# A fused two-layer transformer block: where a tile's int4 codes are loaded and converted, and where its first half unit is multiplied

## The chip, the cores and the metric

The kernel runs on 1 core of one Trainium2 chip. The metric is the device time of one execution in microseconds (us). The engines are TensorE (PE in the profile), VectorE (DVE), ScalarE (ACT), GpSimd (POOL) and SyncE (SP), whose queue issues every transfer of this program. Each engine works through its own instructions in order and waits on semaphores.

## What is computed

x has 8 sequences of 256 tokens with 512 features in float32. Four steps are added to it one after the other, each on a layer norm of x:

```python
x = x + _L0_attn_ref(_layernorm(x), wq, wk, wv, wo)        # 32 heads of 16, rotary, causal softmax
x = x + _L0_ffn_ref(_layernorm(x), gate_q, gate_s, up_q, up_s, down_q, down_s)
x = x + _L1_attn_ref(_layernorm(x), ...)                   # powers of a gate's logarithm, and a SwiGLU
x = x + _L1_ffn_ref(_layernorm(x), router_w, ...)          # top 2 of 8 low-rank experts
```

The change is in the second step and where the first one ends. The second step's weights are int4 codes q with a scale s for each output row and group of 128 inputs:

```python
W[o, i] = q[o, i] * s[o, i // 128]                         # I = 1792 hidden, H = 512
gate_score = silu(einsum('bsh,ih->bsi', x, Wg))
intermediate = gate_score * einsum('bsh,ih->bsi', x, Wu)
return einsum('bsi,hi->bsh', intermediate, Wd)
```

## The kernel before

**Precision.** Every float32 operand is split in a high part (the cast to the matmul's format) and a low part (what is left), and a product of two such operands is three matmuls (`three_pass`, lines 61 to 65). The codes are small integers and need no low part: a product with them is two matmuls.

**Attention** (`attention_phase`) runs one sequence after another. The order of its steps on each engine is written out by hand in lists. At the very end only the steps `at.0`, `o.0.0`, `o.0.1`, `at.1`, `o.1.0` and `o.1.1` of the last sequence are left: `at` turns the attention's output for one tile of 128 tokens by 4 transposes (line 586), ScalarE takes its high part ATH (line 356) and VectorE its low part ATL (line 452); `o` multiplies it with the output projection in 12 matmuls, and VectorE adds the result to X (line 459). Both token tiles use the same PSUM bank, number 7. After each step the engines call `beside(step)`, in which the next phase does its own preparations: the layer norm of the first 12 token tiles for the second step (`norm`, the transposes of `turn` at line 1314, `high`, `low`), and on ScalarE, after `end.at.0`, the conversion of tile 0's codes.

**The quantized layer** has 1792 / 128 = 14 tiles of hidden rows, in three groups (tiles 0 to 4, 5 to 8, 9 to 13), and four blocks of 512 tokens. A unit n is one tile for one block; the units run group by group, in a group block by block, in a block tile by tile: 56 units. The first units of the tiles (`FIRST0`) are 0 to 4, then 20 to 23, then 36 to 40. A unit has two halves, g = 0 (gate) and g = 1 (up). In each half TensorE makes 8 matmuls, two into each of the PSUM banks 0 to 3, one bank for each group of 128 inputs (lines 1441 and 1443). The banks leave PSUM with their scales: ScalarE takes two (`leave`, line 901), and VectorE adds the other two to them (line 1088). GpSimd adds the two sums (`total`, line 812), ScalarE does the SiLU (line 992), VectorE multiplies gate and up (`times_up`, line 1095), ScalarE takes the high part (`split`, line 908) and GpSimd the low part (`low`, line 816). From unit 3 on, TensorE does the down projection of the unit three back behind each half, in 6 matmuls (lines 63 to 65). The T buffers of these sums are used again after two units, so ScalarE's `leave` waits for what was done two units earlier.

**A tile's weights** come in three transfers from SP's queue: the gate and up codes into RGI (line 743), the down codes into RDI (line 747) and the down scales into SC (line 761), each with two buffers. The gate and up codes are converted to floats by ScalarE (`codes(i)`, line 882, in the unit ahead of the tile's first). Code and scale of the down projection are multiplied by VectorE in the tile's first unit (`down_scale`, line 1110), and a unit later ScalarE makes the high part (`down_high`, line 889) and VectorE the low part (`down_low`, line 1115). Semaphore s_q counts conversions, s_dl the low parts of down codes. SP's loop for tile i waits for s_q at i - 1, loads the codes of tile i, waits for s_dl at i - 1, and loads down codes and scales of tile i.

Beside all this, in units 2 and 3, VectorE takes the statistics of the last block (line 1062); GpSimd's `power(3)` in unit 4 (line 803) stands in front of its `low(2)`. VectorE adds finished blocks to X (`add`, line 1105) at the start and end of some units, among them 22, 23, 38 and 39.

Of the kernel before, what the change touches and what calls it, by code (L numbers as in the profile page):

```python
# [21 lines left out]
P = 128  # L22
D = 512
# [626 lines left out]
class TokenPhase:  # L650
# [87 lines left out]
    def sync(self, sp, attention):  # L738
        d = self.d
        attention.sync(sp)  # L740

        def gate_up(i, src, n):
            sp.dma_start((self.RGI if src is d["gu0"] else self.RG)[:, n % 2, :], src[i // 2, i % 2]
                         ).then_inc(self.s_rg[n % 2], 16)

        def down(i, src, n):
            sp.dma_start((self.RDI if src is d["d0"] else self.RD)[:, n % 2, :],
                         src[i // 2][:, i % 2 * D:(i % 2 + 1) * D]).then_inc(self.s_rd[n % 2], 16)

        for i in range(F0 // P):  # L750
            if i >= 2:
                sp.wait_ge(self.s_q, i - 1)
            gate_up(i, d["gu0"], i)
            if i == 0:
                sp.dma_start(self.sgu[:, :], d["sgu0"]).then_inc(self.s_cst, 16)
                sp.dma_start(self.disc[:, :], d["disc"].to_broadcast([P, G])).then_inc(self.s_cst, 16)
                sp.dma_start(self.point[:, :], d["point"]).then_inc(self.s_cst, 16)
            if i >= 2:
                sp.wait_ge(self.s_dl, i - 1)
            down(i, d["d0"], i)  # L760
            sp.dma_start(self.SC[:, i % 2, :], d["sd0"][i // 2:i // 2 + 1, i % 2 * D:(i % 2 + 1) * D].to_broadcast([P, D])
                         ).then_inc(self.s_sc[i % 2], 16)
        sp.dma_start(self.RA[:, :, :], d["ra"]).then_inc(self.s_ecst, 16)
        sp.dma_start(self.rb[:, :], d["rb"].to_broadcast([P, E8])).then_inc(self.s_ecst, 16)
        sp.dma_start(self.iota[:, :], d["iota"]).then_inc(self.s_ecst, 16)
        sp.wait_ge(self.s_q, 13)
        sp.dma_start(self.RG[:, 0, :], d["ug"]).then_inc(self.s_rg[0], 16)
        sp.wait_ge(self.s_q, 14)
        gate_up(0, d["gu1"], 15)
        sp.wait_ge(self.s_dl, 13)  # L770
        sp.dma_start(self.SC[:, 0, :], d["bm"]).then_inc(self.s_sc[0], 16)
        for m in range(G + 1):
            if m < 2:
                sp.wait_ge(self.s_dl, 13 + m)
            else:
                sp.wait_ge(self.s_fl, m - 1)
            sp.dma_start(self.RD[:, m % 2, :], d["fuse"][m]).then_inc(self.s_rd[m % 2], 16)
        for i in range(F1 // P):
            if i == 1:
                sp.wait_ge(self.s_ugl, 1)  # L780
            if i >= 2:
                sp.wait_ge(self.s_gul, i - 1)
            if i >= 1:
                gate_up(i, d["gu1"], 15 + i)
            if i < 2:
                sp.wait_ge(self.s_fl, 6 + i)
            else:
                sp.wait_ge(self.s_el, i - 1)
            down(i, d["d1"], 21 + i)
        for j in range(0, NT, 2):  # L790
            sp.wait_ge(self.s_y, j + 2)
            sp.dma_start(self.out[j:j + 2].rearrange("a p n -> p a n"), self.X[:, j:j + 2, :]).then_inc(self.s_st, 16)
        sp.wait_ge(self.s_st, 16 * NT // 2)
# [68 lines left out]
    def scalar(self, act, attention):  # L862
# [87 lines left out]
        def beside(step):  # L950
            if step in ("xt.0", "xt.1"):
                t = 2 * int(step[-1])
                norm(0, t)
                norm(0, t + 1)
            highs = ("score.15", "pv.4", "score.21", "score.23", "end", "end.at.0")
            norms = ("pv.3", "flip.18", "pv.5", "score.23")
            if step in highs:
                n = 2 * highs.index(step)
                high(n // 4, n % 4, 5)
                high(n // 4, n % 4 + 1, 6)  # L960
            if step in norms:
                n = 2 * norms.index(step)
                norm(n // 4 + 1, n % 4)
                norm(n // 4 + 1, n % 4 + 1)
            if step == "end.at.0":
                codes(0)
            if step == "end.at.1":
                act.wait_ge(self.s_cst, 48)
                nc.scalar.activation(self.cdis[:, :], self.disc[:, :], ACT.Exp, scale=-1.0).then_inc(self.s_cd, 1)

        attention.scalar(act, beside)
        for n in range(N0):
# [1 line left out]
            if n in NORM_AT:  # L974
                norm(*NORM_AT[n])
            for i in range(F0 // P):
                if FIRST0[i] - 1 == n and i > 0:
                    codes(i)
                if FIRST0[i] + 1 == n:
                    down_high(i)  # L980
# [73 lines left out]
    def vector(self, dve, attention):  # L1054
# [36 lines left out]
        def times_up(n):  # L1091
            dve.wait_ge(self.s_silu, n + 1)
            dve.wait_ge(self.s_sum, 2 * n + 2)
            t = self.T[:, (2 * n + 1) % 4, 0, :]
            nc.vector.tensor_tensor(t, t, self.T[:, 2 * n % 4, 0, :], ALU.mult).then_inc(self.s_h, 1)
# [96 lines left out]
        def beside(step):  # L1192
# [7 lines left out]
            if step in lows:  # L1200
                n = 2 * lows.index(step)
                low(n // 4, n % 4, 5)
                low(n // 4, n % 4 + 1, 6)

        attention.vector(dve, beside)
        dve.wait_ge(self.s_cst, 48)
        for n in range(N0):
            if n >= 4 and VISIT[n - 4][3]:
                add(n - 4, (2, 3))
            leave(n, 0)  # L1210
            if n >= 1:
                times_up(n - 1)
            leave(n, 1)
            if n in NORM_AT:
# [1 line left out]
            if n >= 3 and VISIT[n - 3][3]:  # L1216
                add(n - 3, (0, 1))
            for i in range(F0 // P):
                if FIRST0[i] == n:
                    down_scale(i)  # L1220
                if FIRST0[i] + 1 == n:
                    down_low(i)
# [84 lines left out]
    def tensor(self, pe, attention):  # L1307
# [110 lines left out]
        def beside(step):  # L1418
            turns = ("proj.1.0.0", "proj.1.1.1", "turn.1.0.1.1", "turn.1.1.1.1", "end", "end.at.0")
            if step in turns:  # L1420
                for n in (2 * turns.index(step), 2 * turns.index(step) + 1):
                    if n >= 2:
                        pe.wait_ge(self.s_xlo, n - 1)
                    turn(n // 4, n % 4, 5 + n % 2)

        attention.tensor(pe, beside)
        for n in range(N0):
            h, b, i = UNITS0[n]
            for g in range(2):
                m = 2 * n + g  # L1430
                if g == 0 and FIRST0[i] == n:
                    pe.wait_ge(self.s_q, i + 1)
                if g == 0 and h == 0 and i == 0:
                    pe.wait_ge(self.s_xlo, 4 * b + 4)
                for k in bank_order(m):
                    if g == 0 and k == 0 and n >= 1 and n - 1 in NORM_AT:
                        L, t = NORM_AT[n - 1]
                        pe.wait_ge(self.s_xlo, 4 * L + t + 1)
                    elif m >= 1:
                        left(m - 1, k)  # L1440
                    nc.tensor.matmul(PB[k][:, :], self.Q[i % 6][:, g, k, :], self.XTH[:, b, k, :],  # L1441
                                     start=True, stop=False)
                    nc.tensor.matmul(PB[k][:, :], self.Q[i % 6][:, g, k, :], self.XTL[:, b, k, :],  # L1443
                                     start=False, stop=True).then_inc(self.s_gu, 1)
                if g == 1 and n in NORM_AT:
                    left(m, 0)
                    turn(*NORM_AT[n], 0)
# [190 lines left out]
```

## Time and profile before

| | us |
|---|---|
| median of 3 runs | 1415.07 |
| lowest, highest | 1414.2, 1416.7 |
| the profiled execution | 1414.42 |
| its span in the profile | 1412.6 |
| quantized layer in it, first and last code conversion | 526.5, 810.3 |

The span is the time between the first and the last recorded instruction; 1.8 us of the execution lie around it. A row of the timeline gives the start in us, the duration, the engine, the line, the operation, what it writes and reads, and in brackets how long the engine was idle before it and what released it. Matmuls overlap: the distance between two starts is their cost, not their duration. The granted clock of TensorE is 1.00 at 2.4 GHz and 0.50 at 1.2 GHz.

### The profile page before, as it was taken

To read this page: it belongs to the slowest core of one execution; us is meant where nothing else is said; L and a number is where in the kernel's file an instruction comes from. 1 tells how busy PE (TensorE), PEld (TensorE's weight loads), DVE (VectorE), ACT (ScalarE), POOL (GpSimd) and SP (SyncE) were. 2 spreads that over 40 slices of the span, in tenths; PEclk is the share of its full clock that TensorE was granted. 3 is DMA by queue.
4 is the path that set the end of the run, shared out by engine and by line. 5 is a ranking of instruction groups with operands and counts; after the bars stand their busy time and mean duration, and the time that the engine had idled before them with its cause. 6 is when DMAs were issued, how large, how long until landed. Compare 5 with 4: busy or idle time off the path is not lost.

```text
span 1412.6 us, 22295 instructions
## 1 busy us (share of the span) xinstructions
PE 1335.7 (95%) x8176; PEld 1106.7 (78%) x8176; DVE 904.2 (64%) x1641; ACT 745.4 (53%) x1512; POOL 359.5 (25%) x262
## 2 busy tenths in 40 slices
PE   4999999999999977999899899999999999999996
PEld 3788888888888755788688687787888888888885
DVE  6888888887888885766766687766622222223445
ACT  4777686777767785655655666633221121123332
POOL 4010100001110104666666576621110030120000
PEclk9999999999999999999999999999999999999998
DMA  3300000000000012200210220010000020000001
GB/s 142 103 1 1 1 0 0 0 0 0 0 0 0 20 51 67 75 1 2 81 38 1 74 76 8 16 46 23 23 23 23 0 67 0 23 1 0 31 30 60
DMA packets 15495, 39.24 MB, mean 28 GB/s; under 512 B 2240, under 2 KB 2624, under 8 KB 14912
## 3 DMA queue, kind: packets, MB, share of 16 engines
q1 hardware_dynamic: 15424, 38.30, 8.2%
q8 instruction: 44, 0.72, 0.2%
q14 instruction: 27, 0.22, 0.1%
HBM read 34.10 MB, written 4.19 MB: 27 GB/s over the span
## 4 chain that ended last, share of the span: by engine, by line
PE 81%; DVE 11%; ACT 3%; issue 2%; DMA 2%; POOL 1%; SPq 0%; DVEq 0%; ACTq 0%; POOLq 0%
PE PB L63 17%; PE PB L65 17%; PE PB L64 17%; PE PB L1441 6%; PE PB L1443 6%; PE PB L550 5%; PE PB L513 2%; PE PB L565 2%; PE PB L538 2%; DVE tT L1088 1%; PE PB L1314 1%; DVE taKTT L423 1%; DVE anmx L431 1%; DMA tRGI<-in_gu 1%; DVE X L1105 1%
## 5 line engine op out<-in xcount | busy, mean ns | idle before, releaser
L1088 DVE SCALAR_TENSOR_TENSOR tT<-PB,tsgu,tT 128x512 f32<-128x512 f32 x224 | 157.8, 746 | 115.3 <-PE PB L1443 90.9
L812 POOL TENSOR_TENSOR tT<-tT 128x512 f32<-128x512 f32 x112 | 170.0, 1517 | 160.3 <-DVE tT L1088 160.3
L901 ACT ACTIVATE tT<-PB,tsgu 128x512 f32<-128x512 f32 x224 | 142.0, 686 | 114.6 <-PE PB L1443 107.5
L1441 PE MATMUL PB<-tXTH,tQ 128*128 128x512 f32 x448 | 179.2, 400 | 21.2 <-ACT tT L901 10.5
L341 ACT ACTIVATE taPR<-PB,anmx 128x128 f32<-128x128 f32 (+1 forms) x512 | 174.0, 429 | 35.8 <-DVE anmx L431 33.3
L1443 PE MATMUL PB<-tXTL,tQ 128*128 128x512 f32 x448 | 176.4, 394 | 0.0
L280 POOL TENSOR_TENSOR taRA<-taRA,taRB 128x512 f32<-128x512 f32 x32 | 44.9, 1404 | 391.0 <-DVE taRB L406 391.0
L1278 DVE TENSOR_TENSOR tHF<-PB,tSG 128x512 f32<-128x512 f32 x40 | 27.7, 692 | 180.8 <-PE PB L65 180.8
L431 DVE TENSOR_REDUCE anmx<-PB 128x2 f32<-128x512 f32 (+1 forms) x192 | 128.4, 684 | 16.3 <-PE PB L533 9.0
L63 PE MATMUL PB<-tXTH,tGUH 128*128 128x512 f32 x320 | 125.2, 391 | 0.0
L1441 PEld LDWEIGHTS PB<-tXTH,tQ 128*128 128x128 f32 x448 | 85.0, 190 | 51.0 <-DVE tT L1088 17.8
L65 PE MATMUL PB<-tXTH,tGUL 128*128 128x512 f32 x320 | 124.6, 389 | 0.0
L64 PE MATMUL PB<-tXTL,tGUH 128*128 128x512 f32 x320 | 124.5, 389 | 0.0
L550 PE MATMUL PB<-ident,taPR 128*128 128x128 f32 x768 | 115.7, 276 | 6.0 <-ACT taPR L341 3.1
L63 PE MATMUL PB<-taWH,taXTH 128*128 128x256 f32 x384 | 114.7, 299 | 1.5 <-DVE taXTL L385 1.2
L64 PE MATMUL PB<-taWL,taXTH 128*128 128x256 f32 x384 | 109.8, 286 | 0.0
L65 PE MATMUL PB<-taWH,taXTL 128*128 128x256 f32 x384 | 109.7, 286 | 0.0
L550 PEld LDWEIGHTS PB<-ident,taPR 128*128 128x128 f32 x768 | 85.8, 141 | 15.4 <-issue 8.5
L1443 PEld LDWEIGHTS PB<-tXTL,tQ 128*128 128x128 f32 x448 | 85.2, 190 | 16.1
L1026 ACT ACTIVATE tSG<-PB 128x512 f32<-128x512 f32 x40 | 23.9, 598 | 133.9 <-PE PB L65 133.8
L437 DVE COPY taPT<-PB 128x512 f32<-128x512 f32 x128 | 85.6, 685 | 9.5 <-PE PB L550 8.7
L824 POOL TENSOR_TENSOR tGUL<-tRG,tGUH 128x1024 fp32r<-128x1024 f32 x10 | 24.0, 2399 | 257.4 <-ACT tGUH L924 257.4
(171 smaller groups left out, 3190.3 us busy)
## 6 DMA issues: line engine op xcount, KB each, us to landing
tRGI<-in_gu SPq DMA_DIRECT2D x14, 512.0 KB, 4.9
tRG<-in_gu SPq DMA_DIRECT2D x10, 512.0 KB, 3.5
X<-in_x SPq DMA_DIRECT2D x8, 512.0 KB, 3.5
out<-X SPq DMA_DIRECT2D x8, 512.0 KB, 2.8
tRDI<-in_d SPq DMA_DIRECT2D x14, 256.0 KB, 2.7
tSC<-in_sd SPq DMA_DIRECT2D x14, 256.0 KB, 4.2
X<-in_wqkvo SPq DMA_DIRECT2D x3, 1024.0 KB, 7.4
tRD<-in_d SPq DMA_DIRECT2D x10, 256.0 KB, 3.2
```

The source lines that it names most:

```text
L63: nc.tensor.matmul(out, lhs[0], rhs[0], start=first, stop=False)
L64: nc.tensor.matmul(out, lhs[0], rhs[1], start=False, stop=False)
L65: return nc.tensor.matmul(out, lhs[1], rhs[0], start=False, stop=last)
L341: ins = nc.scalar.activation(PR[:, j, h * w:(h + 1) * w], SC[j][:, h * w:(h + 1) * w], ACT.Exp, bias=nmx[:, j, h:h + 1])
L431: nc.vector.tensor_reduce(nmx[:, j, 0:heads], SC[j][:, :].rearrange("p (h n) -> p h n", h=heads), axis=AXX, op=ALU.max, negate=True).then_ ...
L437: nc.vector.tensor_copy(PT[:, u % 2, 2 * j - 2:2 * j, P:384], TP[n % 2][:, :].rearrange("p (h n) -> p h n", h=2)).then_inc(tp_free[n % 2], 1)
L550: ins = nc.tensor.transpose(TP[n % 2][:, c * P:(c + 1) * P], PR[:, j, c * P:(c + 1) * P], ident[:, :])
L812: nc.gpsimd.tensor_tensor(t[:, 0, :], t[:, 0, :], t[:, 1, :], ALU.add).then_inc(self.s_sum, 1)
L901: nc.scalar.activation(self.T[:, m % 4, p, :], PB[k][:, :], ACT.Identity, scale=self.sgu[:, c:c + 1]).then_inc(self.s_ta, 1)
L1088: nc.vector.scalar_tensor_tensor(t, PB[k][:, :], self.sgu[:, c:c + 1], t, ALU.mult, ALU.add).then_inc(self.s_tv, 1)
L1441: nc.tensor.matmul(PB[k][:, :], self.Q[i % 6][:, g, k, :], self.XTH[:, b, k, :], start=True, stop=False)
L1443: nc.tensor.matmul(PB[k][:, :], self.Q[i % 6][:, g, k, :], self.XTL[:, b, k, :], start=False, stop=True).then_inc(self.s_gu, 1)
```

## The change

Four things are changed.

1. SP's loop loads the codes of tile i ahead of the down codes and scales of tile i - 1, instead of behind them. The waits keep their meaning for each transfer: codes of tile i wait until tile i - 2 is converted, down codes of tile i until the low part of tile i - 2 is made.
2. ScalarE converts tiles 0, 1 and 2 after `end`, `end.at.0` and `end.at.1`; before, tile 0 after `end.at.0`, and tiles 1 and 2 in units 0 and 1.
3. TensorE multiplies the first half of unit 0 after `end.at.1`, between the transposes of the second token tile and its output projection. VectorE's additions for this half (`leave(0, 0)`) stand there too, ahead of the last addition to X.
4. VectorE scales tile 0's down codes after `end.at.0`; before, at the end of unit 0.

```diff
-        for i in range(F0 // P):
-            if i >= 2:
-                sp.wait_ge(self.s_q, i - 1)
-            gate_up(i, d["gu0"], i)
+        for i in range(F0 // P + 1):
+            if i < F0 // P:
+                if i >= 2:
+                    sp.wait_ge(self.s_q, i - 1)
+                gate_up(i, d["gu0"], i)
...
-            if i >= 2:
-                sp.wait_ge(self.s_dl, i - 1)
-            down(i, d["d0"], i)
+            if i >= 1:
+                if i >= 3:
+                    sp.wait_ge(self.s_dl, i - 2)
+                down(i - 1, d["d0"], i - 1)
...
-            if step == "end.at.0":
-                codes(0)
+            ends = ("end", "end.at.0", "end.at.1")
+            if step in ends:
+                codes(ends.index(step))
...
-                if FIRST0[i] - 1 == n and i > 0:
+                if FIRST0[i] - 1 == n and i > 2:
                     codes(i)
...
+            if step == "end.at.0":
+                down_scale(0)
+            if step == "end.at.1":
+                dve.wait_ge(self.s_cst, 48)
+                leave(0, 0)
+
         attention.vector(dve, beside)
-        dve.wait_ge(self.s_cst, 48)
...
-            leave(n, 0)
             if n >= 1:
+                leave(n, 0)
                 times_up(n - 1)
...
-                if FIRST0[i] == n:
+                if FIRST0[i] == n and i > 0:
                     down_scale(i)
...
+            if step == "end.at.1":
+                coded(0, 0)
+
+        def coded(n, g):
...
         attention.tensor(pe, beside)
         for n in range(N0):
-            h, b, i = UNITS0[n]
             for g in range(2):
                 m = 2 * n + g
...
+                if m > 0:
+                    coded(n, g)
```

`coded(n, g)` holds the lines of the loop that it replaces: its waits and the 8 matmuls of a half unit.

On SP's queue, from the first transfer of the quantized layer on: tRGI are a tile's codes, tRDI its down codes, tSC its down scales, t_q and t_dl the semaphores s_q and s_dl. Before:

```order
L743 DMA tRGI<-in_gu 128x1024 [waits fr_full1]
L755 DMA tsgu<-in_sgu 128x112
L756 DMA tdisc<-in_disc 128x6
L757 DMA tpoint<-in_point 128x1
L747 DMA tRDI<-in_d 128x512
L761 DMA tSC<-in_sd 128x512
L743 DMA tRGI<-in_gu 128x1024
L747 DMA tRDI<-in_d 128x512
L761 DMA tSC<-in_sd 128x512
L743 DMA tRGI<-in_gu 128x1024 [waits t_q]
L747 DMA tRDI<-in_d 128x512 [waits t_dl]
```

And now:

```order
L743 DMA tRGI<-in_gu 128x1024 [waits fr_full1]
L756 DMA tsgu<-in_sgu 128x112
L757 DMA tdisc<-in_disc 128x6
L758 DMA tpoint<-in_point 128x1
L743 DMA tRGI<-in_gu 128x1024
L747 DMA tRDI<-in_d 128x512
L763 DMA tSC<-in_sd 128x512
L743 DMA tRGI<-in_gu 128x1024 [waits t_q]
L747 DMA tRDI<-in_d 128x512
L763 DMA tSC<-in_sd 128x512
L743 DMA tRGI<-in_gu 128x1024 [waits t_q]
L747 DMA tRDI<-in_d 128x512 [waits t_dl]
```

Tile 1's codes have moved ahead of tile 0's down codes, tile 2's ahead of tile 1's, and so on to the last.

On ScalarE at the end of attention: taATH is ATH, tXTH the high part of the normed and turned tokens, tQ a tile's converted codes, tT the evicted sums. Before:

```order
L875 CAST tXTH<-PB 128x4x128 x2
L356 CAST taATH<-PB 128x512
L875 CAST tXTH<-PB 128x4x128 x2
L882 CAST tQ_51<-tRGI 128x1024
L356 CAST taATH<-PB 128x512
L969 ACTIVATE tcdis<-tdisc 128x6
L901 ACTIVATE tT<-PB,tsgu 128x512 x2
L882 CAST tQ_52<-tRGI 128x1024
L901 ACTIVATE tT<-PB,tsgu 128x512 x2
```

And now:

```order
L877 CAST tXTH<-PB 128x4x128 x2
L884 CAST tQ_51<-tRGI 128x1024
L356 CAST taATH<-PB 128x512
L877 CAST tXTH<-PB 128x4x128 x2
L884 CAST tQ_52<-tRGI 128x1024
L356 CAST taATH<-PB 128x512
L884 CAST tQ_53<-tRGI 128x1024
L972 ACTIVATE tcdis<-tdisc 128x6
L903 ACTIVATE tT<-PB,tsgu 128x512 x4
```

All three conversions stand ahead of the first eviction, the first of them ahead of the first ATH.

On VectorE at the same place: taATL is ATL, and tSC<-tRDI,tSC the scaling of tile 0's down codes. Before:

```order
L452 TENSOR_TENSOR taATL<-PB,taATH 128x512
L1078 TENSOR_TENSOR tXTL<-PB,tXTH 128x4x128 x2
L459 TENSOR_TENSOR X<-X,PB 128x512
L452 TENSOR_TENSOR taATL<-PB,taATH 128x512
L459 TENSOR_TENSOR X<-X,PB 128x512
L1088 SCALAR_TENSOR_TENSOR tT<-PB,tsgu,tT 128x512 x4
L1110 TENSOR_TENSOR tSC<-tRDI,tSC 128x512
```

And now:

```order
L452 TENSOR_TENSOR taATL<-PB,taATH 128x512
L1081 TENSOR_TENSOR tXTL<-PB,tXTH 128x4x128 x2
L1113 TENSOR_TENSOR tSC<-tRDI,tSC 128x512
L459 TENSOR_TENSOR X<-X,PB 128x512
L452 TENSOR_TENSOR taATL<-PB,taATH 128x512
L1091 SCALAR_TENSOR_TENSOR tT<-PB,tsgu,tT 128x512 x2
L459 TENSOR_TENSOR X<-X,PB 128x512
```

The scaling and the first two of unit 0's additions have moved ahead of an addition to X each.

## Rows read from the trace of the kernel before

**Rows 1.** The page, part 1: busy time, share of the span, instructions.

```profile
PE 1335.7 (95%) x8176; PEld 1106.7 (78%) x8176; DVE 904.2 (64%) x1641; ACT 745.4 (53%) x1512; POOL 359.5 (25%) x262
```

**Rows 2.** Stretches: start:end, length, busy us and instructions per engine, clock, DMA share, GB/s.

```profile
701.30:704.30 3.00, 3.00 (x9) 2.15 (x8) 2.95 (x6) 1.01 (x2) 2.30 (x2) 0.50 0.27 111
720.00:775.00 55.00, 55.00 (x245) 45.54 (x244) 35.01 (x53) 31.00 (x52) 35.81 (x27) 1.00 0.00 0
```

**Rows 3.** Waits from 530 to 900: who for whom, total us, times, longest.

```profile
ACT tQ L882 <- DMA tRGI<-in_gu: 17.7, 5, 4.1
...
PE PB L1441 <- ACT tT L901: 10.5, 7, 4.0
```

**Rows 4.** Timeline of SP's queue: issues of the codes of tiles 3, 8, 12, 13.

```profile
546.75 0.43 SPq L743 DMA_DIRECT2D tRGI<-in_gu  x1
...
687.14 0.43 SPq L743 DMA_DIRECT2D tRGI<-in_gu  x1
...
795.07 0.43 SPq L743 DMA_DIRECT2D tRGI<-in_gu  x1
...
805.71 0.43 SPq L743 DMA_DIRECT2D tRGI<-in_gu  x1
```

**Rows 5.** Tiles tRGI (first row), tSC (others): ns min/median/max, first and last start.

```profile
DMA to landing us min/median/max: 3.4/4.9/6.7
...
L1110 DVE TENSOR_TENSOR tSC<-tRDI,tSC x14: 681/1774/1789, 539.5 to 819.7; 128x512 f32<-128x512 int32 x14
...
L1115 DVE TENSOR_TENSOR tDL<-tSC,tDH x14: 679/682/1792, 545.2 to 825.1; 128x512 fp32r<-128x512 f32 x14
...
DMA to landing us min/median/max: 3.2/4.2/5.9
```

**Rows 6.** Timeline of ScalarE: ATH, the conversions of tiles 0 and 3.

```profile
524.29 0.60 ACT L356 CAST taATH<-PB 128x512 fp32r<-128x512 f32 x1
...
526.48 1.05 ACT L882 CAST tQ<-tRGI 128x1024 fp32r<-128x1024 int32 x1
...
551.85 1.04 ACT L882 CAST tQ<-tRGI 128x1024 fp32r<-128x1024 int32 x1 [3.63 <-DMA tRGI<-in_gu]
```

**Rows 7.** Timeline of VectorE: ATL, and pairs of additions of units 2, 2, 3, 4.

```profile
525.16 0.68 DVE L452 TENSOR_TENSOR taATL<-PB,taATH 128x512 fp32r<-128x512 f32 x1
...
547.49 1.40 DVE L1088 SCALAR_TENSOR_TENSOR tT<-PB,tsgu,tT 128x512 f32<-128x512 f32 x2
...
553.59 1.41 DVE L1088 SCALAR_TENSOR_TENSOR tT<-PB,tsgu,tT 128x512 f32<-128x512 f32 x2 [4.10 <-ACT tT L901]
...
563.77 1.41 DVE L1088 SCALAR_TENSOR_TENSOR tT<-PB,tsgu,tT 128x512 f32<-128x512 f32 x2 [3.26 <-ACT tT L901]
...
573.31 1.41 DVE L1088 SCALAR_TENSOR_TENSOR tT<-PB,tsgu,tT 128x512 f32<-128x512 f32 x2 [2.03 <-ACT tT L901]
```

**Rows 8.** Timeline of TensorE: starts and waits at the places named.

```profile
531.75 0.50 PE L63 MATMUL PB<-taWH,taATH 128*128 128x512 f32 x1 [1.40 <-DVE taATL L452]
...
534.61 0.39 PE L1441 MATMUL PB<-tXTH,tQ 128*128 128x512 f32 x1
...
536.42 0.39 PE L1441 MATMUL PB<-tXTH,tQ 128*128 128x512 f32 x1
...
573.62 0.63 PE L1441 MATMUL PB<-tXTH,tQ 128*128 128x512 f32 x1
...
694.01 0.47 PE L1441 MATMUL PB<-tXTH,tQ 128*128 128x512 f32 x1 [1.63 <-ACT tT L901]
...
700.91 0.50 PE L1441 MATMUL PB<-tXTH,tQ 128*128 128x512 f32 x1 [2.26 <-DVE tT L1088]
...
801.55 0.47 PE L1441 MATMUL PB<-tXTH,tQ 128*128 128x512 f32 x1 [1.24 <-ACT tT L901]
...
808.44 0.50 PE L1441 MATMUL PB<-tXTH,tQ 128*128 128x512 f32 x1 [2.26 <-DVE tT L1088]
...
812.07 0.47 PE L1441 MATMUL PB<-tXTH,tQ 128*128 128x512 f32 x1 [0.85 <-ACT tT L901]
```

More of the change, by code:

```diff
@@ L757, in sync @@
                 sp.dma_start(self.point[:, :], d["point"]).then_inc(self.s_cst, 16)
-            if i >= 2:
-                sp.wait_ge(self.s_dl, i - 1)
-            down(i, d["d0"], i)
-            sp.dma_start(self.SC[:, i % 2, :], d["sd0"][i // 2:i // 2 + 1, i % 2 * D:(i % 2 + 1) * D].to_broadcast([P, D])
-                         ).then_inc(self.s_sc[i % 2], 16)
+            if i >= 1:
+                if i >= 3:
+                    sp.wait_ge(self.s_dl, i - 2)
+                down(i - 1, d["d0"], i - 1)
+                sp.dma_start(self.SC[:, (i - 1) % 2, :], d["sd0"][(i - 1) // 2:(i + 1) // 2, (i - 1) % 2 * D:((i - 1) % 2 + 1) * D
+                                                                  ].to_broadcast([P, D])).then_inc(self.s_sc[(i - 1) % 2], 16)
         sp.dma_start(self.RA[:, :, :], d["ra"]).then_inc(self.s_ecst, 16)
@@ L1424, in beside @@
                     turn(n // 4, n % 4, 5 + n % 2)
+            if step == "end.at.1":
+                coded(0, 0)
+        def coded(n, g):
+            h, b, i = UNITS0[n]
+            m = 2 * n + g
+            if g == 0 and FIRST0[i] == n:
+                pe.wait_ge(self.s_q, i + 1)
+            if g == 0 and h == 0 and i == 0:
+                pe.wait_ge(self.s_xlo, 4 * b + 4)
+            for k in bank_order(m):
+                if g == 0 and k == 0 and n >= 1 and n - 1 in NORM_AT:
+                    L, t = NORM_AT[n - 1]
+                    pe.wait_ge(self.s_xlo, 4 * L + t + 1)
+                elif m >= 1:
+                    left(m - 1, k)
+                nc.tensor.matmul(PB[k][:, :], self.Q[i % 6][:, g, k, :], self.XTH[:, b, k, :],
+                                 start=True, stop=False)
+                nc.tensor.matmul(PB[k][:, :], self.Q[i % 6][:, g, k, :], self.XTL[:, b, k, :],
+                                 start=False, stop=True).then_inc(self.s_gu, 1)
         attention.tensor(pe, beside)
         for n in range(N0):
-            h, b, i = UNITS0[n]
             for g in range(2):
                 m = 2 * n + g
[L1431 to L1444, printed above, removed]
+                if m > 0:
+                    coded(n, g)
                 if g == 1 and n in NORM_AT:
```

## The prediction, made before the changed kernel had run

> **What bounds the kernel now.** I read the page first: TensorE is busy 95% of the span [rows 1]. So time is to be had only where TensorE stands still or runs at half clock. A stretch in the middle of the quantized layer shows the full pace: 55.00 us busy of 55.00 [rows 2]. There and elsewhere one 128x512 matmul follows the next after 0.227 us (the two halves of unit 0, 8 matmuls each, began at 534.61 and 536.42 [rows 8]), so a half unit of 8 code matmuls and 6 of the down projection takes 14 x 0.227 = 3.17 us, a unit 6.35. The waits between 530 and 900 us say who breaks this pace: the conversion of the codes stood 17.7 us, 5 times, on the landing of the codes, and TensorE 10.5 us on ScalarE's evictions [rows 3]. These are one trouble: ScalarE works in order, so while it waits to convert tile i it evicts nothing, and VectorE and TensorE starve behind it.
>
> SP's queue shows why the codes are late. Tile 3's transfer was issued at 546.75, directly behind the down codes and scales of tile 2; in the later groups tile 8's at 687.14, tile 12's at 795.07 and tile 13's at 805.71 [rows 4]. None waited for its own buffer, which was free one conversion earlier, but for s_dl, the low part of the down codes two tiles back. A landing takes 3.4 to 6.7 us, 4.9 in the middle [rows 5]. Tile 3 was converted at 551.85 [rows 6], 5.1 us after its issue.
>
> **The change, part by part.** "Advance" is how much earlier than in the profiled run something starts. I play the queues forward with the spacings of the rows; times that stand in no row come from that.
>
> *1. The end of attention.* Converting tile 0 moves ahead of ScalarE's first ATH. It ran at 526.48 for 1.05 us, ATH at 524.29 [rows 6]. The next instruction can start 0.95 after it, so ATH slips to 525.24. VectorE's ATL began at 525.16, kept by its own queue [rows 7], so it slips only to about 525.85: the first output projection starts 0.7 later, and so does what hangs on it, up to the transposes of the second token tile, which now end at 531.1. Behind them TensorE had waited 1.40 us, until 531.75 [rows 8]. There the first half of unit 0 goes in: 8 x 0.227 = 1.8 us, 531.1 to 532.9, about as long as that wait with the delay. The 12 matmuls of the projection (2.7 us) end at 535.65, and the second half of unit 0 starts there instead of at 536.42: advance 0.75. The conversions of tiles 1 and 2 cost nothing in their new places, since ScalarE is idle around the second ATH until unit 0's first eviction; VectorE's scaling for tile 0 (0.68 us) lies in its wait for the projection. Tile 2's codes are issued when tile 0 is converted, at 525.3, and have landed by 532 even at 6.7 us.
>
> *2. Units 0 and 1.* ScalarE loses two conversions of 0.95 there; the table load in front of the first SiLU stays. VectorE's first pair of additions for unit 2 moves from 547.49 to 545.65: advance 1.85 [rows 7].
>
> *3. Units 2 to 4.* Tile 3's codes are issued at about 527.9, when tile 1 is converted, so nothing waits for them: ScalarE converts at 546.3 instead of 551.85 and evicts from 547.2, and VectorE's second pair of unit 2 starts at 547.95 instead of 553.59: advance 5.65. Tile 4's codes stand behind tile 2's down codes (s_dl reaches 1 at 543.9) and are issued at 544.85; with 5.1 us they land at 550 and are wanted at 552.2. Now another engine is late. Behind that pair VectorE has a low part (0.68), a down scaling, which mostly takes 1.77 [rows 5], and statistics (1.2), so its first pair of unit 3 is at 552.8. TensorE's last two banks wait for it, and the second pair of unit 3 starts at 554.7 instead of 563.77: advance 9.1 [rows 7]. From there the order is as before: VectorE's moments, GpSimd's power and low part, ScalarE's eviction, VectorE's second pair of unit 4 at 564.2 instead of 573.31, and TensorE begins unit 5 at 564.1 instead of 573.62, an advance of 9.5 [rows 7, 8]. **First group: 9.5 us.** Nothing later in it waits on a transfer, so it carries through.
>
> *4. The second group.* Tile 8's codes are issued at tile 6's conversion, near 676, instead of 687.14. The wait of 1.63 us at 694.01 goes. The wait of 2.26 at 700.91 is VectorE's [rows 8]: two additions to X, a low part, a scaling and two more additions to X lie between its pairs. Played from 690.6, when the banks are full, its pair for unit 23 is at 696.75 and TensorE may go on at 697.5, where it would at 696.3; so 1.1 of the 2.26 stay. Behind that wait the granted clock was 0.50, 1.2 of 2.4 GHz, through the 3.00 us shown, with TensorE busy in all of it [rows 2]: half of it was lost, 1.5 us, and 0.2 more at its flanks. With the shorter idle time ahead of it I count these 1.7 as gone. **1.63 + 1.16 + 1.7 = 4.5 us.**
>
> *5. The third group.* The same: 1.24 at 801.55 and 1.16 of the 2.26 at 808.44 go, and 0.85 at 812.07, where tile 13's codes came late [rows 8]; they are now issued near 795, ahead of their conversion at 804. The matmuls just behind a wait come 0.3 us apart instead of 0.23, some ten of them, and the wait of the next half for VectorE goes too: 0.9. **1.24 + 1.16 + 0.85 + 0.9 = 4.2 us.**
>
> *6. What else moves.* Down codes and scales of a tile are issued behind the next tile's codes, which wait for a conversion (s_q). Queued behind that wait on SP are only they, and who wants them is VectorE's scaling. Tile 2's is the tightest: scales issued at 544.3, wanted at 549.85, landing 3.2 to 5.9 [rows 5]: late by 0.35 at most, so I take nothing. After the last unit all is as before.
>
> The low part is the place where the trace leaves room: its median is 0.68 us, its longest 1.79, as long as a scaling [rows 5]. The Trainium skill (GPSIMD Engine Reference, Specifications) says that GpSimd shares its SBUF interfaces with VectorE and contends with VectorE instructions that have two SBUF inputs. By that, engines that run closer could make every low part take the longer time; it is rival a below, and the sum goes by the median.
>
> **Sum.** 9.5 + 4.5 + 4.2 = 18.2 us off the profiled execution's 1414.4 is 1396.2; off the median of the runs, 1415.1, it is 1396.9. I say 1396.5.
>
> **The rivals.** *a. The two engines collide more.* If the low parts of tiles 0 to 3 all took 1.79 instead of 0.68, VectorE's line in step 3 would be 4 x 1.1 = 4.4 us longer: 1400.9. For it: VectorE is the late engine there. Against: the median [rows 5]. *b. They collide less.* Three scalings at 0.68 instead of 1.77 give 3.3 us back: 1393.2. The shortest scaling speaks for it, the median against. *c. Half clock stays.* In units 1 to 4 TensorE keeps idle pieces of 1 to 1.4 us. In before, half clock followed the wait of 2.26 at 700.91 and not the one at 808.44 [rows 2, 8]. A stretch costs 1.7 us as above, two 3.4, less what VectorE's work hides: 1398 to 1400. *d. The codes are still late*, since those of tile i+1 stay behind the down codes of tile i-1 in the queue. For tile 4 the margin is 2.2 us at a landing of 5.1, and 0.6 at 6.7. If half of the gain were lost to it, 1405.6. *e. Slower.* SP holds a tile's down codes back until the tile before it is converted; VectorE works in order, stands at the scaling, and its additions behind that hold TensorE. The margins between issue and want are 5.5 us for tile 2, 7.4 for tile 7 and 5.6 for tile 13, some 6.2 on the mean, and 13 tiles have such a scaling. To lose more than 18.2 us, landings would have to take 6.2 + 18.2 / 13 = 7.6 us on the mean, where the longest took 5.9 [rows 5]. At 9 us it would be 13 x 2.8 = 36 us: 1433. Nothing in the profile speaks for it.
>
> **How the numbers follow.** Forecast, with at most one stretch at half clock, 0.56; a 0.12, b 0.10, c with two or more 0.12, d 0.08, e 0.02. The range of 8 in 10 takes in the forecast, a, b and c with a little around them: 1391.5 to 1401. A difference under 0.2% (2.8 us) a measurement of this kernel can't tell from no change. Faster by more than that is all but e and that part of d in which nearly no wait goes: 0.96; within it 0.02; slower 0.02.
>
> **What would show it.** In the profile after: the conversions' wait for landing codes, 17.7 us, all but gone; code matmuls ahead of the second output projection, near 531; unit 5 near 564; the clock at 1.00 in groups two and three; no wait of VectorE for scales. I would be wrong if conversions still waited for transfers, if the scalings did, or if unit 5 started later than 567: then VectorE's line is longer than I played it.

## The result, and the profile after

| | before | after |
|---|---|---|
| median, us | 1415.0 (4 runs, 1414.2 to 1416.7) | 1397.1 (4 runs, 1396.6 to 1397.7) |
| profiled execution, us | 1414.4 | 1396.6 |
| its span, us | 1412.6 | 1394.8 |

The ratio is 0.9872, with a 95% interval of 0.9855 to 0.9889: 17.9 us, or 1.3%, less. The prediction was 1396.5, in a range of 1391.5 to 1401.

The page of the changed kernel, part 1 (busy time, share of the span, instructions) and part 4 (the chain that ended last, by engine):

```profile
PE 1330.2 (95%) x8176; PEld 1105.2 (79%) x8176; DVE 902.1 (65%) x1641; ACT 745.5 (53%) x1512; POOL 359.2 (26%) x262
...
PE 81%; DVE 11%; ACT 3%; issue 2%; POOL 1%; DMA 0%; DVEq 0%; POOLq 0%; ACTq 0%
```

TensorE's busy time fell by 5.5 us against [rows 1] with the same 8176 matmuls; three stretches at half clock, in which they are long, are gone (below). The share of the chain that lay on DMA was 2% and is now 0%.

The waits from 530 to 885 us (who for whom, total us, times, longest), which answer to [rows 3]:

```profile
DVE tT L1091 <- ACT tT L903: 7.4, 6, 2.0
ACT tT L903 <- POOL tHL L818: 6.4, 4, 4.4
PE PB L1450 <- DVE tT L1091: 5.9, 7, 1.3
...
PE PB L1450 <- ACT tT L903: 2.3, 4, 0.9
```

The 17.7 us in which ScalarE's conversions stood on landing codes are gone; no row of that kind is left. TensorE's waits for ScalarE fell from 10.5 to 2.3 us. Its waits for VectorE, 5.9 us after 8.7 before, are now the largest.

Three stretches (start:end, length, busy us and instructions of each engine, clock, DMA share, GB/s), one around the start of each group:

```profile
530.00:590.00 60.00, 54.65 (x230) 39.92 (x230) 47.11 (x70) 41.09 (x67) 36.16 (x25) 1.00 0.23 73
665.00:720.00 55.00, 53.91 (x238) 44.07 (x237) 40.96 (x59) 34.77 (x57) 38.80 (x27) 1.00 0.18 58
775.00:815.00 40.00, 38.92 (x172) 31.66 (x171) 32.09 (x44) 27.69 (x45) 29.54 (x20) 1.00 0.34 106
```

In the kernel before, TensorE was busy 48.49, 51.11 and 35.65 us of the same stretches, at a clock of 0.91 and 0.97 in the first two; three pieces of it ran at half clock, 1.2 GHz: the one of [rows 2] and these two.

```profile
551.00:558.00 7.00, 4.37 (x11) 3.48 (x12) 4.41 (x6) 5.13 (x8) 2.92 (x2) 0.51 0.19 61
...
571.00:575.00 4.00, 4.00 (x12) 3.06 (x12) 1.97 (x4) 2.48 (x5) 2.87 (x3) 0.57 0.24 96
```

Now the clock is 1.00, 2.4 GHz, in all three stretches.

The timelines at the places that the prediction named. SP's issues of the codes of tiles 3, 4, 8 and 13, against [rows 4]:

```profile
527.65 0.43 SPq L743 DMA_DIRECT2D tRGI<-in_gu  x1
...
544.63 0.43 SPq L743 DMA_DIRECT2D tRGI<-in_gu  x1
...
666.89 0.33 SPq L743 DMA_DIRECT2D tRGI<-in_gu  x1
...
781.11 0.43 SPq L743 DMA_DIRECT2D tRGI<-in_gu  x1
```

Tile 3's codes are on their way 19 us earlier, tile 8's 20 and tile 13's 25; tile 4's, still behind tile 2's down codes, are issued at 544.63 (predicted: 544.85).

TensorE at the end of attention, in units 3 to 5, and in the later groups, against [rows 8]:

```profile
530.63 0.47 PE L1450 MATMUL PB<-tXTH,tQ 128*128 128x512 f32 x1
...
532.56 0.40 PE L63 MATMUL PB<-taWH,taATH 128*128 128x512 f32 x1
...
535.29 0.39 PE L1450 MATMUL PB<-tXTH,tQ 128*128 128x512 f32 x1
...
553.47 0.50 PE L1450 MATMUL PB<-tXTH,tQ 128*128 128x512 f32 x1 [1.28 <-DVE tT L1091]
...
564.17 0.47 PE L1450 MATMUL PB<-tXTH,tQ 128*128 128x512 f32 x1 [0.52 <-ACT tT L903]
...
688.38 0.50 PE L1450 MATMUL PB<-tXTH,tQ 128*128 128x512 f32 x1 [1.09 <-DVE tT L1091]
...
791.50 0.50 PE L1450 MATMUL PB<-tXTH,tQ 128*128 128x512 f32 x1 [1.07 <-DVE tT L1091]
```

The first half of unit 0 begins at 530.63 and fills the wait of 1.40 us ahead of the second output projection. At the starts of the groups two and three one wait of 1.09 and one of 1.07 are left, both for VectorE. Later in the third group TensorE still waits four times, 0.42 to 1.73 us, as it did before.

VectorE in units 2 to 4, against [rows 7]:

```profile
545.36 1.40 DVE L1091 SCALAR_TENSOR_TENSOR tT<-PB,tsgu,tT 128x512 f32<-128x512 f32 x2
...
547.73 1.41 DVE L1091 SCALAR_TENSOR_TENSOR tT<-PB,tsgu,tT 128x512 f32<-128x512 f32 x2 [0.37 <-ACT tT L903]
...
554.59 1.40 DVE L1091 SCALAR_TENSOR_TENSOR tT<-PB,tsgu,tT 128x512 f32<-128x512 f32 x2
555.91 0.68 DVE L1118 TENSOR_TENSOR tDL<-tSC,tDH 128x512 fp32r<-128x512 f32 x1
556.51 1.78 DVE L1113 TENSOR_TENSOR tSC<-tRDI,tSC 128x512 f32<-128x512 int32 x1
...
564.13 1.41 DVE L1091 SCALAR_TENSOR_TENSOR tT<-PB,tsgu,tT 128x512 f32<-128x512 f32 x2 [2.03 <-ACT tT L903]
```

**Where the time came from.** One instruction per half unit, GpSimd's `total`, exists in all kernels, so the distance between the same one in two traces is the advance at that place. The parts of attention ahead of the change are the same code, but start up to 1.6 us apart from run to run; VectorE's last normalisation (line 446) marks that offset, 0.21 us here, and is taken off. Part of it fits the clock: experiments 1, 3, 4, 5 and 7 come 0.8 to 1.2 us late, and their traces show half clock for 3.4 us from 501 on (experiment 8, 0.95 late, from 516 on), which the other traces don't have there. The first group gained 8.96 us, the second 4.79 and the third 4.65: 18.4. At four additions of VectorE near the end (line 1193, at 1371.74; before line 1190, at 1390.42) the lead is still 18.68, offset and all, and at the end it is 17.8: the last 0.9 us were given back (below).

### The profile page after: what moved, and what is told of

Its sections match the earlier page's. It is cut to its first block, busy times and chain, and to the rows that moved or that the text cites. A ratio compares the mean times of both kernels' runs of the same rounds, so it can differ in the third digit from the quotient of the medians.

```text
span 1394.8 us, 22295 instructions
## 1 busy us (share of the span) xinstructions
PE 1330.2 (95%) x8176; PEld 1105.2 (79%) x8176; DVE 902.1 (65%) x1641; ACT 745.5 (53%) x1512; POOL 359.2 (26%) x262
## 4 chain that ended last, share of the span: by engine, by line
PE 81%; DVE 11%; ACT 3%; issue 2%; POOL 1%; DMA 0%; DVEq 0%; POOLq 0%; ACTq 0%
PE PB L63 17%; PE PB L65 17%; PE PB L64 17%; PE PB L1450 6%; PE PB L1452 6%; PE PB L550 5%; PE PB L513 3%; PE PB L565 2%; PE PB L538 2%; DVE tT L1091 1%; DVE X L1108 1%; PE PB L1322 1%; DVE taKTT L423 1%; DVE anmx L431 1%; PE PB L1411 1%
```

## The experiments

All times are medians. Ratios are against the kernel before, run on the same chip. "Gains of the groups" are advances against the kernel before with the offset taken off, so they can be set beside 8.96, 4.79 and 4.65.

**1. The transfers alone.** The kernel before, with SP's new order and nothing else (the first hunk of the change).

```diff
-        for i in range(F0 // P):
-            if i >= 2:
-                sp.wait_ge(self.s_q, i - 1)
-            gate_up(i, d["gu0"], i)
+        for i in range(F0 // P + 1):
+            if i < F0 // P:
+                if i >= 2:
+                    sp.wait_ge(self.s_q, i - 1)
+                gate_up(i, d["gu0"], i)
...
-            down(i, d["d0"], i)
+                down(i - 1, d["d0"], i - 1)
```

> The kernel before with SP's new order alone: a tile's codes ahead of the down codes of the tile before it, conversions and first half unit in their old places. My theory (the codes' landing behind s_dl held ScalarE, and everything behind it): groups two and three gain all they gained in the changed kernel, 4.8 and 4.6 us; in the first group VectorE's second pair of unit 2 comes near 549.8 (553.59 before), and from there VectorE sets the pace, so some 7 of the 9 us are gained: about 1398.9 us. Rival (the conversions in attention's end and the half unit there make the first group's gain): under 2 us in the first group, 1404 us or more.

Measured: 1398.5 us (1396.8 to 1399.0), ratio 0.9878 [0.9862, 0.9895]. Gains of the groups: 7.07, 4.79, 4.61. So SP's order is worth 16.5 of the 18.4 us, and in the groups two and three all of it.

**2. Everything but the transfers.** The changed kernel with SP's old order (the same hunk reversed).

> The changed kernel with SP's old order. My theory: tile 3's codes are issued behind tile 2's down codes at about 544.6, so unit 2 stands for them until near 549.7, tile 4 again; the first group gains 2 to 3 us, the other two groups nothing, and the waits of ScalarE for codes in units 22, 38 and 39 are back: about 1412 us. Rival (conversions moved out of the busy units are what counts): the first group gains 5 us or more, 1409 us or less.

Measured: 1412.1 us (1411.2 to 1413.6), ratio 0.9977 [0.9967, 0.9986]. Gains: 1.89, 1.40, -0.41. The waits from 530 to 885 us of this run:

```profile
ACT tQ L882 <- DMA tRGI<-in_gu: 18.4, 5, 4.1
...
PE PB L1448 <- ACT tT L901: 12.4, 8, 4.5
```

And one stretch at the start of the second group, as above:

```profile
665.00:720.00 55.00, 51.08 (x222) 40.96 (x221) 35.92 (x52) 34.03 (x57) 36.76 (x24) 1.00 0.25 77
```

The wait for codes is as long as in [rows 3], 18.4 us: work brought forward only reaches the late transfer earlier. The 1.40 us of the second group are not from waits that went. They stand there as before (1.66 and 2.26 us, before 1.63 and 2.26), but the clock over the stretch is 1.00 where it was 0.97, with no half clock behind the long wait. That is the price of this one stretch, measured by its absence: 1.4 us. It also means that the half clock of the kernel before doesn't come with these waits every time.

The two halves add up: 7.07 + 1.89 = 8.96 in the first group.

**3. The first half unit back in unit 0.** The changed kernel, with `coded(0, 0)` and `leave(0, 0)` behind the end of attention again.

```diff
-            if step == "end.at.1":
-                dve.wait_ge(self.s_cst, 48)
-                leave(0, 0)
...
         attention.vector(dve, beside)
+        dve.wait_ge(self.s_cst, 48)
...
+            leave(n, 0)
             if n >= 1:
-                leave(n, 0)
                 times_up(n - 1)
...
-            if step == "end.at.1":
-                coded(0, 0)
...
-                if m > 0:
-                    coded(n, g)
+                coded(n, g)
```

> The changed kernel with the first half of unit 0, and VectorE's additions for it, back behind the last output projection. My theory: it filled 1.4 us in which TensorE stood, and all engines of the first units hang on it, so unit 0's second half starts 1.3 to 1.5 us later and this carries through the group: 1398.5 us. Rival (VectorE sets the pace in units 1 to 4, so the start doesn't matter): the same time as the changed kernel, 1397.1 us, with VectorE's second pair of unit 4 near 564.1 as now.

Measured: 1398.5 us (1397.6 to 1400.1), ratio 0.9885 [0.9869, 0.9902]. The kernel was 1.66 us behind the changed one through unit 3, and then only 0.5: the first group gained 8.44. What gave 1.1 us back stands in unit 3. VectorE's rows there:

```profile
558.59 0.68 DVE L1118 TENSOR_TENSOR tDL<-tSC,tDH 128x512 fp32r<-128x512 f32 x1
559.19 0.68 DVE L1113 TENSOR_TENSOR tSC<-tRDI,tSC 128x512 f32<-128x512 int32 x1
```

And GpSimd's:

```profile
558.75 2.27 POOL L814 TENSOR_TENSOR tT<-tT 128x512 f32<-128x512 f32 x1 [0.24 <-DVE tT L1091]
```

In the changed kernel the same scaling took 1.78 us (the row at 556.51 above) beside a GpSimd instruction of 1.67:

```profile
556.07 1.67 POOL L814 TENSOR_TENSOR tT<-tT 128x512 f32<-128x512 f32 x1 [0.23 <-DVE tT L1091]
```

Here the scaling took 0.68 and GpSimd 2.27: one of the two waited for the other, and here it was the engine that had time. The starts don't tell why. In both traces GpSimd starts 0.16 us behind VectorE's low part and the scaling 0.60 behind it. So the 1.1 us may be the luck of this one execution. The expected 1398.5 was met as a number, but this trace doesn't bear it out: of the 1.1 us between the spans of the two profiled runs, 1.0 is the offset and 0.4 to 0.5 the half unit, less 0.4 in the tail. The other three executions took 0.9 to 2.5 us more than the profiled one; whether GpSimd won in them no trace shows. The half unit's place is worth 1.66 us where it stands, and 0.5 to 1.7 behind the first group.

**4. Tile 0's conversion back behind ATH.** Tile 0 is converted after `end.at.0`, together with tile 1.

```diff
-            ends = ("end", "end.at.0", "end.at.1")
-            if step in ends:
-                codes(ends.index(step))
+            if step == "end.at.0":
+                codes(0)
+                codes(1)
+            if step == "end.at.1":
+                codes(2)
```

> The changed kernel with tiles 0 and 1 converted after end.at.0 and tile 2 after end.at.1, so that nothing stands ahead of the first ATH. My theory: ATL starts 0.7 us earlier, both output projections too, and unit 0's second half starts near 534.6 instead of 535.29; tile 2's codes are then issued 2 us later, near 527.4, and their landing may hold ScalarE's first eviction to about 533.3: a gain of 0.6 us in the first group, 1396.5 us, which timing can't tell from 1397.1, but the timeline can. Rival (the later landing costs more than ATH gains): the second half is no earlier, and VectorE's second pair of unit 0 comes later than 536.85.

Measured: 1395.7 us (1394.5 to 1396.3), ratio 0.9859 [0.9842, 0.9875]. The first group gained 9.70, 0.74 more than with the change; the medians differ by 1.4, with intervals that overlap. So this part of the change cost about the 0.7 us that the prediction took for it.

**5. The statistics two units earlier.** What is late in units 3 and 4 was taken to be VectorE's and GpSimd's work for the last block's layer norm.

```diff
-STATS_AT = {(3, 0): 2, (3, 1): 3, (4, 0): 44, (4, 1): 45, (5, 0): 49, (5, 1): 50,
+STATS_AT = {(3, 0): 0, (3, 1): 1, (4, 0): 44, (4, 1): 45, (5, 0): 49, (5, 1): 50,
```

> The changed kernel with the statistics of the last block (VectorE, in units 2 and 3) in units 0 and 1, and so GpSimd's power in unit 2 instead of 4. My theory (in the first group VectorE's line now sets the pace, and GpSimd's low part behind the power that waits for the moments ends it): VectorE's first pair of unit 2 comes 2 us later, but its second pair of unit 4 near 560.5 instead of 564.13, and unit 5 of TensorE near 562 instead of 564.17: 2 us less, 1395 us. Rival (it is the transfers or ScalarE that still hold the first group): no gain, or 2 us more from the later unit 2.

Measured: 1396.7 us (1396.1 to 1396.8), ratio 0.987 [0.9855, 0.9885]. The first group gained 9.30, only 0.34 more than with the change. TensorE in units 2 and 3:

```profile
549.29 0.79 PE L1450 MATMUL PB<-tXTH,tQ 128*128 128x512 f32 x1 [1.91 <-DVE tT L1091]
...
552.55 0.77 PE L1450 MATMUL PB<-tXTH,tQ 128*128 128x512 f32 x1 [1.19 <-ACT tT L903]
553.12 0.63 PE L1452 MATMUL PB<-tXTL,tQ 128*128 128x512 f32 x1
553.54 0.63 PE L1450 MATMUL PB<-tXTH,tQ 128*128 128x512 f32 x1
```

The wait for VectorE, in the changed kernel 1.28 us in unit 3, came a unit earlier, 1.91 us, and the next one is for ScalarE, 1.19. Behind both matmuls start 0.42 us apart in place of 0.227: half clock, from 548.9 to 555.8, which the changed kernel does not have. The waits for VectorE in units 3 and 4 went, as expected, but the expectation that the move would pay was wrong. The statistics in units 0 and 1 lay in VectorE's way too. How much of the missing 1.7 us is the half clock (12 matmuls 0.2 us further apart, 2.4 us at most, an estimate) this run doesn't separate.

**6. The statistics into attention's end.** Half of them stand where VectorE waits for the output projection, the other half in unit 0.

```diff
-STATS_AT = {(3, 0): 2, (3, 1): 3, (4, 0): 44, (4, 1): 45, (5, 0): 49, (5, 1): 50,
+STATS_AT = {(3, 0): -1, (3, 1): 0, (4, 0): 44, (4, 1): 45, (5, 0): 49, (5, 1): 50,
...
             if step == "end.at.0":
                 down_scale(0)
+                stats(3, (0, 1))
...
                 if STATS_AT[L, 1] == n:
+                    if L == 3:
+                        attention.tail_free(dve)
                     stats(L, (2, 3))
```

`tail_free` makes VectorE wait for its own last addition of attention, so that the statistics read finished tokens.

> The changed kernel with these statistics still earlier: two token tiles after end.at.0, where VectorE stands, the other two and the moments in unit 0. My theory: nothing of unit 2 is delayed now, TensorE runs at its full pace of 3.17 us a half unit from unit 3 on, and begins unit 5 at 560.7 instead of 564.17: 3.5 us less, 1393.6 us. Rival as for the run before: no change, 1397.

Measured: 1391.8 us (1391.2 to 1392.3), ratio 0.9834 [0.9821, 0.9847]: 5.3 us under the changed kernel, where 3.5 were expected. The first group gained 13.54, 4.58 more than with the change. TensorE's waits in it:

```profile
540.58 0.50 PE L1453 MATMUL PB<-tXTH,tQ 128*128 128x512 f32 x1 [0.68 <-ACT tT L903]
...
545.81 0.50 PE L1453 MATMUL PB<-tXTH,tQ 128*128 128x512 f32 x1 [0.87 <-ACT tT L903]
...
548.78 0.47 PE L1453 MATMUL PB<-tXTH,tQ 128*128 128x512 f32 x1 [0.23 <-ACT tT L903]
```

From 549 on no wait of TensorE is left in units 3 to 5, where the changed kernel waits 1.28 at 553.47 and 0.52 at 564.17, with 0.56 between. So that work of VectorE and GpSimd was what was late there, as the prediction's step 3 had it.

**7. Both.** Experiments 4 and 6 together.

> Both improvements together: these statistics early, and tile 0 converted behind the first ATH. My theory: they are in different places and add up, 3.5 + 0.7 us less than the changed kernel: 1392.9 us. Rival: tile 2's codes, then issued 2 us later, or VectorE's own line in units 0 and 1, eat the 0.7: 1393.6 us.

Measured: 1391.0 us (1390.1 to 1392.0), ratio 0.9829 [0.9815, 0.9842]. First group 14.17, 0.63 more than in experiment 6.

**8. The scaling with one input.** To see whether the collision of VectorE with GpSimd needs two inputs from SBUF, the scaling in the changed kernel multiplies by a constant; the scales of the down projection are left out of the result.

```diff
-            nc.vector.tensor_tensor(self.SC[:, i % 2, :], self.RDI[:, i % 2, :], self.SC[:, i % 2, :], ALU.mult
+            nc.vector.tensor_scalar(self.SC[:, i % 2, :], self.RDI[:, i % 2, :], 0.0125, None, ALU.mult
```

> The changed kernel with VectorE's down scaling reading one SBUF tensor (the codes times a constant) instead of two; the down scales are left out of the computation, so this is no version, but it prices the collision with GpSimd. My theory (an instruction with two SBUF inputs waits for GpSimd's to end, one with a single input doesn't): every scaling takes 0.7 us or less instead of 1.77, the first group gains 2 us or more, and TensorE's waits of 1.09 and 1.07 us in units 23 and 39 nearly go: 1393 us. Rival (any VectorE instruction that only works in SBUF collides, or the time is that of reading int32): the scalings stay at 1.77 us and the time at 1397.

Measured: 1395.8 us (1393.5 to 1396.1), ratio 0.9858 [0.9843, 0.9874]. The instructions that write tSC (ns min/median/max, first and last start):

```profile
L1113 DVE TENSOR_SCALAR tSC<-tRDI x14: 415/1509/1522, 528.6 to 800.4; 128x512 f32<-128x512 int32 x14
```

The instruction takes 0.41 us alone instead of 0.68 [rows 5], and still 1.51 in most places: 1.09 on top, as with two inputs (0.68 to 1.77). Only its own 0.27 us were saved, at each of the 14 scalings: the first group gained 10.00, 1.04 more than with the change, and the waits in units 23 and 39 fell only to 0.82 us each. So the expectation failed: this instruction collides with one input from SBUF as well. The rival that every VectorE instruction on SBUF alone collides isn't right either: VectorE's statistics (line 1065), which read X alone, take 0.67 to 0.70 us in all traces, with GpSimd at work or not.

**9. Additions to X behind the pair.** Experiment 7, and where a block of a group is finished the additions of its tokens 2 and 3 stand behind the next unit's first pair.

```diff
-            if n >= 4 and VISIT[n - 4][3]:
-                add(n - 4, (2, 3))
             if n >= 1:
                 leave(n, 0)
+            if n >= 4 and VISIT[n - 4][3]:
+                add(n - 4, (2, 3))
+            if n >= 1:
                 times_up(n - 1)
```

> The run with statistics and tile 0 moved, with one change: where a block of a group is finished, VectorE's additions of its tokens 2 and 3 to X stand behind the first pair of additions of the unit that follows, not ahead of it. It tests what holds TensorE for 1.09 us at 684.61 in unit 23 (and alike in unit 39), the last waits for an engine behind a group's start. Theory, VectorE's own row of work: between its pairs at 677.66 and 683.81 stand two additions (1.27), a low part (0.82), a scaling (1.77) and two additions (1.27). With the last two behind the pair it starts 1.19 earlier, at 682.6, and its banks are free before TensorE wants them at 683.36. So both waits go, with the four wider spaced matmuls behind each (0.32): 2 x 1.4 = 2.8 us, from 1391.0 to 1388.2. The other three places where a block ends in a group have no wait, so nothing moves there. Rival, another engine is as late: ScalarE's two evictions of the same half start at 683.25, behind the high part of the scaled codes, and end 0.7 after VectorE's new pair; then TensorE still waits some 0.3 to 0.6 there for ScalarE, and 1.0 to 1.6 us are gained: 1389.4 to 1390. Slower, over 1391.5, if TensorE's down projection of tokens 2 and 3 (wanted at 689) then waited for the moved additions, at all 11 block ends.

Measured: 1386.4 us (1385.9 to 1388.0), ratio 0.9794 [0.978, 0.9807]. It is the best kernel of this study: 2.1% under the kernel before and 10.8 us under the changed one (in a series of runs in which the kernel before took 1416.1). VectorE in units 22 and 23:

```profile
676.55 1.28 DVE L1110 TENSOR_TENSOR X<-X,PB 128x512 f32<-128x512 f32 x2
677.74 0.81 DVE L1120 TENSOR_TENSOR tDL<-tSC,tDH 128x512 fp32r<-128x512 f32 x1
678.48 1.77 DVE L1115 TENSOR_TENSOR tSC<-tRDI,tSC 128x512 f32<-128x512 int32 x1
680.18 1.40 DVE L1093 SCALAR_TENSOR_TENSOR tT<-PB,tsgu,tT 128x512 f32<-128x512 f32 x2
```

And TensorE at the same place:

```profile
680.97 0.50 PE L1456 MATMUL PB<-tXTH,tQ 128*128 128x512 f32 x1
681.31 0.40 PE L1458 MATMUL PB<-tXTL,tQ 128*128 128x512 f32 x1
681.63 0.50 PE L1456 MATMUL PB<-tXTH,tQ 128*128 128x512 f32 x1
```

The wait of 1.09 is gone, so it was VectorE's. But 0.69 us were gained there (0.65 in the third group), not 1.4: TensorE now starts its last two banks at 680.97 and 681.63, 0.66 apart, which is how far apart VectorE's two additions start and a bank comes free, where two matmuls take 0.45. And the expectation was wrong that no other end of a block had a wait. In experiment 7 TensorE had stood 0.53 us in unit 8, 0.54 in unit 49 and 1.73 in unit 54, each time for a pair behind additions to X. The first two went and the third fell to 0.52, which brought 0.80, 0.76 and 1.15. Together: 0.80 + 0.69 + 0.65 + 0.76 + 1.15 = 4.05 us, so the sum came out above the 2.8 expected with a smaller piece at each place. The spans of the two profiled runs differ by 5.3: 1.6 us more are the offset at the end of attention, and 0.4 were lost in the tail.

## Why the prediction was right

**Step 1, the end of attention.** Right in its place and nearly in its size. The half unit stands from 530.63 to 532.56, predicted 531.1 to 532.9; the second half begins at 535.29, 0.9 us earlier without the offset, predicted 0.75. Experiment 4 shows the price of the conversion ahead of ATH, 0.74 against 0.7 taken.

**Steps 2 and 3, the first group.** VectorE's pairs stand at 545.36, 547.73, 554.59 and 564.13, where 545.65, 547.95, 554.7 and 564.2 were predicted, and unit 5 begins at 564.17 against 564.1. The gain counted was 9.5 us and is 8.96. The step that was mis-sized is the last one: I took TensorE's start of unit 5 for the gain, while VectorE's pair of unit 4, for which I had 9.1, is what the rest follows. The offset of 0.21 is in the rows but is no gain either.

**Step 4, the second group.** 4.5 predicted, 4.79 measured. The wait of 1.63 went. Of the 2.26 us, 1.09 are left, where I had 1.1 (though my own starts, 697.5 and 696.3, leave 1.2). For the half clock I had 1.7; experiment 2 puts it at 1.4, and shows that it can stay away with both waits in place. So this term can't be put down to the shorter wait alone; that it came true may be luck. The remaining 0.6 us, for which I had nothing, fit the wider spaced matmuls behind the two waits.

**Step 5, the third group.** 4.2 predicted, 4.65 measured; 1.07 us of wait are left. The three waits gave 3.28, so the term for spacing, 0.9, was nearer 1.4.

**Step 6.** No row shows a wait of VectorE for down codes or scales. ScalarE's wait for GpSimd's `low` (6.4 us in 4 pieces, the T buffer of two units earlier) is not new: it was 6.1 in 4 pieces before.

**The sum.** 18.2 predicted, 18.4 measured. It is closer than its terms: the first group came out 0.5 under, the other two 0.3 and 0.45 over.

**What I did not see.** The sum of the three is 18.4, but 17.8 arrived. The loss is at the very end of the kernel, in the last expert work, which the change doesn't touch. In the changed kernel:

```profile
1373.00:1377.00 4.00, 3.13 (x15) 3.16 (x16) 1.21 (x3) 3.43 (x6) 0.00 (x0) 0.51 0.70 262
1377.00:1380.00 3.00, 3.00 (x15) 3.00 (x15) 0.11 (x1) 0.51 (x2) 0.00 (x0) 0.51 0.03 8
```

And in the kernel before, at the corresponding place:

```profile
1394.00:1398.00 4.00, 4.00 (x22) 4.00 (x21) 0.25 (x2) 1.72 (x5) 0.00 (x0) 0.57 0.38 141
```

TensorE falls to half clock there in both kernels, and stayed at it longer in the changed one. From the four additions named above to the end it is 22.2 us before and 23.0 after, and between 21.7 and 22.8 in the nine experiments. The shortest of them (experiment 7) has as long a piece at half clock as the changed kernel. So it varies by about a microsecond with no pattern that these runs show, and may cost or give as much in the next kernel. Why is open.

**The rivals.** *a*, *b*: experiment 3 shows that a collision can go either way, by 1.1 us; in the changed kernel the low part of unit 3 took 0.68 and its scaling 1.78, as in the median of before. *c*: no half clock stayed in the three groups. In experiment 5 it came, beside a wait of 1.91 in place of 1.28, and in experiment 2 waits of 2.26 had none behind them, so how near it was can't be said. *d*: tile 4's codes were issued at 544.63 and converted at 552.00 with no wait. *e*: no scaling waited. From the issue of the scales to the scaling it was 5.5 us for tile 2, 7.2 for tile 7 and 5.8 for tile 13 (predicted 5.5, 7.4 and 5.6), and the longest landing of scales took 5.4.

## What to carry to other kernels

In one queue that works in order, sort the transfers by when they are wanted and by what each waits for. Here a transfer whose own buffer was free stood behind another one's semaphore, and that was 16.5 of 18.4 us; moving the work that uses it, alone (experiment 2), brought 1.9 us where it was moved. When one wait is removed, list what the next engine does between two evictions: moving statistics and additions out of VectorE's row, at the places where banks are waited for, brought another 10 us by the medians, some 9 by the advances (experiments 6 and 9), and moving them to a place where VectorE was wanted as well (experiment 5) brought 0.3.

## What the runs showed of the hardware

**Some instructions of VectorE and GpSimd exclude each other.** In experiment 3, GpSimd's `total` started at 558.75, between VectorE's low part (558.59) and its scaling, and took 2.27 us in place of the 1.29 that it takes alone; both VectorE instructions kept their 0.68. In the changed kernel it started at the same distance behind the low part and took 1.67; the scaling took 1.78 and ended 0.55 behind GpSimd. This reads as a lock held for a whole instruction. The Trainium skill (SBUF — State Buffer, Who interferes with whom) says so: VectorE with two SBUF inputs, or in a mode with two ports, and GpSimd share a pair of ports, and the one that issues first has it until it ends. The added 1.09 us agree. Who issued first the recorded starts don't tell: GpSimd's start and the scaling's both lie within the low part's time, in the same order and at the same distances in both outcomes. Of the 90 places of this kind in the ten traces with this scaling, GpSimd gave way in 18, and each time it had been idle for only 0.24 or 0.25 us before; in the 63 places where it had been idle for longer the scaling always gave way, and in 9 with the short idle time too. Experiment 8's instruction with one input collided too; the same section names `tensor_scalar` as able to enter a mode with two ports, and its 0.41 us against 0.68 fit that, though no row names the mode. VectorE's statistics, with one input, and its additions from PSUM (line 1091 in the changed kernel, 0.73 to 0.75 us each in every trace) didn't collide.

**One stretch at half clock cost 1.4 us.** It lay in the second group (experiment 2), and it came or stayed away with the same waits ahead of it: the clock is 0.97 in the kernel before and 1.00 in experiment 2 over the stretch from 665 to 720.

**Behind a wait for VectorE, TensorE keeps VectorE's pace.** In unit 23 of the changed kernel, behind the wait at 688.38, matmuls start 0.33 us apart in place of 0.227. They come in twos, one pair for each bank, and VectorE frees a bank every 0.66 us, so the distance fits its pace; why the second of a pair is late as well no row shows.
